# A windowed-attention block on one Trainium2 core: ScalarE's copy ahead of its exponential, GpSimd's LayerNorm steps a slot earlier

## The diff under test

ScalarE's body: in each slot the copy of turned probabilities (of k-2) comes first, then the exponential (of k-1); it was the other way round. GpSimd: the four powers and two scalings of the next LayerNorm move from slots 0, 1 and 2 to slots 7 (of the batch before), 0 and 1; the sums move from slot 6 to 5, the centring from 7 to 6. VectorE's two halves of statistics move from slots 4 and 5 to 3 and 4. SyncE's wait before the residual loads asks for one addition less (x2_ok at 2n - 1 instead of 2n).

```diff
@@ sync, body(n, more)
-                wait(sp, x2_ok, 2 * n)
+                wait(sp, x2_ok, 2 * n - 1)
@@ gpsimd
             front_centre(1, x_second[:, :].rearrange("p (g c) -> p g c", c=C))
+            front_root(0, 0)
+            front_root(0, 1)
...
                     if k == 0 and not last:
+                        front_root(1, 0)
+                        front_root(1, 1)
+                    if k == 1 and not last:
+                        front_scale(n + 1, 0)
+                        front_scale(n + 1, 1)
+                    if k == 5 and more:
+                        front_sums(n + 2)
+                    if k == 6 and more:
+                        front_centre(n + 2)
+                    if k == 7 and more:
                         front_root(0, 0)
                         front_root(0, 1)
-                    if k == 1 and not last:
-                        front_root(1, 0)
-                        front_root(1, 1)
-                    if k == 2 and not last:
-                        front_scale(n + 1, 0)
-                        front_scale(n + 1, 1)
-                    if k == 6 and more:
-                        front_sums(n + 2)
-                    if k == 7 and more:
-                        front_centre(n + 2)
@@ scalar, body(n, first, last)
+                    if not (first and k < 2):
+
+                        wait(act, probs_turned, s0 + k - 1)
+                        probs_t_out()
                     if not (first and k == 0):
                         exp_of(s0 + k - 1, (k - 1) % QUADS)
-                    if not (first and k < 2):
-
-                        wait(act, probs_turned, s0 + k - 1)
-                        probs_t_out()
@@ vector, body(n, first, last, more)
-                    if more and k in (4, 5):
-                        stats_front(n + 2, k - 4)
+                    if more and k in (3, 4):
+                        stats_front(n + 2, k - 3)
```

More of the change, by code:

```diff
@@ L808, in body @@
                 for k in range(QUADS):
-                    if not (first and k == 0):
-                        exp_of(s0 + k - 1, (k - 1) % QUADS)
                     if not (first and k < 2):
@@ L814, in body @@
                         probs_t_out()
+                    if not (first and k == 0):
+                        exp_of(s0 + k - 1, (k - 1) % QUADS)
                     if k == 0:
```

## What the kernel has to compute

```python
h   = layernorm(x, norm1_g, norm1_b)                  # over the 48 channels
hw  = windows(h)                                      # 1024 windows of 8 x 8 = 64 tokens
q, k, v = split(hw @ qkv_w + qkv_b)                   # 3 heads of 16
att = softmax((q * 16**-0.5) @ k.T + rel_bias)        # 64 x 64 per window and head
x   = x + unwindow((att @ v) @ proj_w + proj_b)
out = x + gelu(layernorm(x, norm2_g, norm2_b) @ fc1_w + fc1_b) @ fc2_w + fc2_b
```

## The kernel as it stood

| | us |
|---|---|
| median of 3 runs | 1110.33 |
| lowest and highest | 1105.14, 1111.57 |
| the profiled execution | 1109.31 |
| its span, first to last instruction | 1107.5 |
| busy: PE, VectorE, GpSimd, ScalarE | 1052.1, 800.1, 757.8, 710.7 |

### Its profile

The page is one execution under the profiler, slowest core; times in us unless marked ns, Lnnn a source line. Parts: engine busy times, 40 slices in busy tenths (PEclk is TensorE's granted clock), DMA queues, the critical chain, the costliest instruction groups (busy, mean ns, idle before and its releaser), DMA issues.

```text
span 1107.5 us, 26440 instructions
## 1 busy us (share of the span) xinstructions
PE 1052.1 (95%) x7366; PEld 924.5 (83%) x7366; DVE 800.1 (72%) x2301; ACT 710.7 (64%) x1347; POOL 757.8 (68%) x1174
## 2 busy tenths in 40 slices
PE   2899999999999999999999999998899999999997
PEld 0688888888888888888888888887699999999997
DVE  4667767777777777677777777767477777777773
ACT  1556676666766667666666666665466766666674
POOL 5367765667655677656776667764578888888881
PEclk9989999999999999999999999999699999999999
DMA  1001110001110011100111001100011111111111
GB/s 43 27 16 36 38 36 32 28 32 41 35 35 28 28 43 34 36 28 28 43 35 37 28 28 39 35 25 15 15 29 43 43 43 43 43 43 43 40 40 48
DMA packets 24807, 38.25 MB, mean 35 GB/s; under 512 B 4119, under 2 KB 20698, under 8 KB 24794
## 3 DMA queue, kind: packets, MB, share of 16 engines
q1 hardware_dynamic: 24722, 37.90, 10.9%
q10 hardware_dynamic: 72, 0.20, 0.0%
HBM read 25.50 MB, written 12.58 MB: 34 GB/s over the span
## 4 chain that ended last, share of the span: by engine, by line
issue 34%; PE 32%; POOL 29%; DVE 2%; POOLq 1%; ACT 1%; DMA 1%; ACTq 0%; DVEq 0%
PE scores_ps L594 15%; POOL rstd L377 11%; POOL lowered L464 6%; PE x_ps L587 5%; PE x_ps L581 4%; POOL centred L373 4%; POOL normed L383 3%; PE x_ps L571 3%; PE scores_ps L539 1%; PE mixed_ps L554 1%; POOL small L365 1%; DMA x_in<-in_x 1%; POOL small L359 1%; POOL small L368 1%; POOL small L364 1%
## 5 line engine op out<-in xcount | busy, mean ns | idle before, releaser
L464 POOL TENSOR_TENSOR lowered<-biased,row_top 128x384 f32<-128x384 f32 x256 | 212.1, 829 | 264.1 <-DVE row_top L980 263.6
L787 ACT ACTIVATE probs<-lowered 128x384 f32<-128x384 f32 x256 | 134.3, 525 | 180.7 <-POOL lowered L464 179.8
L377 POOL TENSOR_TENSOR rstd<-small,minus_half 128x4 f32<-128x4 f32 (+1 forms) x160 | 242.9, 1530 | 0.0
L554 PEld LDWEIGHTS mixed_ps<-v_blocks,probs_t 128*128 128x128 f32 x1536 | 196.0, 193 | 44.7 <-ACT probs_t L768 24.4
L539 PE MATMUL scores_ps<-k_blocks,q_blocks 96*128 96x192 f32 x1024 | 225.9, 344 | 1.6 <-DVE q_blocks L968 1.6
L554 PE MATMUL mixed_ps<-v_blocks,probs_t 128*128 128x66 f32 x1536 | 209.4, 273 | 7.8 <-ACT probs_t L768 3.4
L976 DVE TENSOR_TENSOR biased<-scores_ps,pos 128x384 f32<-128x384 f32 x256 | 142.2, 555 | 83.1 <-PE scores_ps L539 79.1
L594 PEld LDWEIGHTS scores_ps<-wfc,hidden 128*128 128x128 f32 x1536 | 181.0, 192 | 6.2 <-issue 0.5
L594 PE MATMUL scores_ps<-wfc,hidden 128*128 128x96 f32 x1536 | 179.9, 274 | 0.3 <-ACT heads_t L803 0.3
L768 ACT ACTIVATE probs_t<-probs_t_ps 128x384 f32<-128x384 f32 x256 | 125.0, 488 | 82.3 <-PE probs_t_ps L546 80.4
L539 PEld LDWEIGHTS scores_ps<-k_blocks,q_blocks 96*128 96x128 f32 x1024 | 163.8, 193 | 4.3 <-DVE q_blocks L968 2.1
(11 more groups left out here) (100 smaller groups left out, 1615.1 us busy)
## 6 DMA issues: line engine op xcount, KB each, us to landing
x<-in_x SPq DMA_DIRECT2D x128, 96.0 KB
out<-x SPq DMA_DIRECT2D x128, 96.0 KB
x_in<-in_x SPq DMA_DIRECT2D x244, 48.0 KB
x_second<-in_x SPq DMA_DIRECT2D x8, 48.0 KB
x_in<-in_x ACTq DMA_DIRECT2D x4, 48.0 KB
pos_in<-in_L_conv_rel_bias_table SPq DMA_DIRECT2D x8, 10.6 KB
wproj<-in_L_conv_proj_w SPq DMA_DIRECT2D x6, 3.0 KB
wfc_in<-in_L_conv_fc_w SPq DMA_DIRECT2D x2, 36.0 KB
```

What stands on the lines that cost most here:

```text
L377: pool.tensor_tensor(rstd[:, groups], small[:, 7, groups], minus_half[:, groups], ALU.pow).then_inc(step, 1)
L464: pool.tensor_tensor(lowered[:, k % 2, :, :], biased[:, k % 2, :, :], broadcast(row_top[:, k % 2, :], 2, TOK), ALU.subtract).then_inc(lowe ...
L554: mm = pe.matmul(mixed_ps[:, at:at + MIX], probs_t[:, h, :], v_blocks[:, part, u, h, :], start=True, stop=True)
L787: act.activation(probs[:, k % 2, :, :, :].rearrange("p h a t -> p a h t"), lowered[:, k % 2, :, :].rearrange("p (a h) t -> p a h t", a=2), ...
```

## On the chip

Run time went down by 1.4%.

The changed kernel takes 1094.44 us (median of 5 runs, 1094.05 to 1095.25) against 1110.33. The ratio is 0.9858, with a 95% interval of 0.9841 to 0.9876: faster by 1.4%. The profiled execution took 1095.25 us, its span is 1093.5, 14.0 under that of before. The forecast was 1108.5 us and no measurable change, so the prediction was wrong. The kernel before varies more from execution to execution than the changed one: in 23 recorded executions, six with a mean granted clock of 0.990 or 0.991 took 1105.5 to 1107.3 us, and 17 with 0.985 to 0.988 took 1108.1 to 1112.5; its profiled execution (1109.31) is one of the latter.

What follows compares the result with a forecast made beforehand. TensorE's slot times in 29 equal batches were taken as the bound. Batches +1.5, first batch -1.7 and -1.6 (clock), last batch zero: -1.8 us, 1107.5 against the profiled 1109.3, 1108.5 in medians; range 1097 to 1121.

Steps and rivals of the forecast that it cites:

- The bound and the wait for normed: Slot 3: TensorE really waits 0.85 us a batch for GpSimd's normed tile; moving GpSimd one slot earlier saves it all.
- Who waits for the later copies: Heads in slot 3 wait 0.47 us for k_blocks, Q projection in slot 5 0.50 for tokens_t; slot 7 gains 0.07.
- What an exp adds in a packed queue: ScalarE, copy first: one exp delays the slot's other copies by 0.50 us, bounds 0.43 and 0.68.
- the batch sum +0.05: Equal batches: -0.38 in slot 3, +0.50 in slot 5, -0.07 in slot 7; +1.5 us over 30 batches.
- First batches: Batch 0: slots 3, 5 and 6 sum to -1.7 us; half of the half-clock stretch's 3.3 us saved, -1.6.
- Statistics and loads at no cost: VectorE, slots 3 and 4: moved statistics wait 0.4 us for x_in, at zero cost, with 0.75 us of room.
- Rival 2: x_in lands late; each further microsecond is one per batch, 1 us beyond gives 1140 us; chance 0.08.
- Last batch: The second LayerNorm's normed sets the moment and GpSimd's chain there is untouched: zero, give or take 2 us.
- rival 3: Inserted exp is hidden in one of the two chains (1095 us) or both (1081 us); chance 0.10.
- Rival 4: exp at 0.43 us, half-speed stretches of first and last batch mostly gone: 1099 us; chance 0.08.
- Rival 1: exp costs 0.68 us, so tokens_t's copies and k_blocks slip by it: 1121 us; chance 0.12.
- Rival 5: Copies first pays only where a mixing waited for one, which matmuls hardly did; already in the forecast.

Runs made afterwards that it cites:

- experiment 1: Changed kernel with ScalarE's old order (exp, then the copy) in every slot: 1079.13 us, ratio 0.9723 to the kernel before.
- experiment 3: Changed kernel with exp ahead of the copy in slots 2 and 4 alone, copy first in the other six: 1074.1 us, ratio 0.9681.
- experiment 9: Kernel before with GpSimd's steps moved and nothing else: 1102.7 us, ratio 0.9944.
- experiment 10: Kernel before with GpSimd's steps moved and the laxer wait of the residual loads, no other edit: 1081.52 us, ratio 0.9748.
- experiment 11: Changed kernel with exp ahead of the copy in slot 2 alone: 1085.8 us.
- experiment 12: Changed kernel with exp ahead of the copy in slot 4 alone: 1083.88 us.
- experiment 4: Changed kernel with a second, unread exponential into a spare tile ahead of each, and a wait for an earlier exponential: 1132.76 us (one run).
- experiment 2: Kernel before with ScalarE's order changed (copy, then exp) and nothing else: 1118.15 us, ratio 1.0079.
- experiment 7: Changed kernel with the statistics back in slots 4 and 5 in every batch: 1096.39 us.
- experiment 8: Changed kernel with the statistics back in slots 4 and 5 in batch 0 alone: 1097.28 us.
- experiment 5: Kernel before with the statistics moved to slots 3 and 4 and nothing else: 1271.35 us (one run).
- experiment 6: Changed kernel with the residual loads' wait as before (x2_ok at 2n): 1255.73 us (one run).

## Review

### Why the prediction was wrong, step by step

- **The bound and the wait for normed (0.85 us a batch): right.** Slot 3 falls to 2.96 where ScalarE doesn't delay it (experiments 1, 3, 9, 10 and 11); forecast were 2.98.
- **Who waits for the later copies: right in kind.** k_blocks before the heads and tokens_t before the Q projection, and no other: both waits are in the rows, each goes with exp first in its own slot (experiments 11, 12), and both together are the 20 us.
- **The failed step is the size of that delay, in "What an exp adds in a packed queue: [...] I take 0.50".** It is 0.41, measured directly in experiment 4 (0.42 and 0.41) and in each batch of the changed kernel. I had taken the middle between starts of 0.43 and 0.55. Both were starts of the copy of turned probabilities behind an exp. The change puts another instruction behind exp, k_blocks or tokens_t, and there the distance is 0.41. What makes it 0.55 at some copies no run here shows. By an estimate, the rule of the Trainium skill (page "ScalarE: Activation LUTs", section "What ACT_TABLE_LOAD costs"), which I had weighed and set aside, gives 0.41 for this instruction: the trace agrees with it. Over two delays and 29 batches this size alone is 5 us of the 14 by which the span came out under the forecast.
- **A second size in the same step:** I added 0.11 for the heads' weight load after k_blocks end. In the row the heads' matmul starts 0.05 behind the copies (408.47 to 408.52), with nothing for the load, so the heads are delayed by 0.27 and not 0.47: 3 us over the batches. Slot 7 gave 0.11 instead of 0.07, and 0.15 in the mean: 2 us.
- By these sizes the batch sum +0.05 becomes +0.05 - 0.18 (two exps of 0.41) - 0.11 - 0.04 = -0.28; measured were -0.26 in the batch shown and -0.30 in the mean. A near cancellation had made the sign hang on a tenth of a microsecond, which 30 batches multiply. The range should have reached lower: its lower bound for an exp was 0.43, above the measured 0.41.
- **First batches: right in kind, too small.** Forecast -3.3, measured -6.0. In batch 0, slot 3 gave 0.96 (forecast 1.0), slot 5 cost 0.41 (0.5) and slot 6 gave 1.29 (1.2). The stretch at half clock (56.2 to 62.9) is gone, which is 3.3 where I counted half. Slot 1 of batch 0 gave 0.91 that I hadn't named, and that isn't the edits' doing: it took 2.99 before and 2.08 in the changed kernel, but 2.99 and 2.98 again in experiments 11 and 12, which have the same code there. The rest nearly cancels: batch 1 gains 0.54 in slot 3 and loses 0.94 in slot 4.
- **What ends the stretch at half clock isn't settled.** It is there with the order alone (experiment 2) and absent in the profiled executions of experiments 7 and 8, where the statistics are in their old slots in batch 0. It may come and go with the same code, as the two groups of times of the kernel before and of experiment 10 suggest. The mean granted clock of whole executions says which kernels are prone to it. With the statistics moved it is 0.989 or more in 21 of 22 executions (the changed kernel and experiments 1, 3, 4, 11, 12; experiments 5 and 6, with their long waits, are left out). With the statistics of batch 0 in their old slots it is 0.988 or less in 33 of 45 (the kernel before and experiments 2, 7, 8, 9, 10). So the statistics' place goes with it. But such a mean doesn't say where the clock was low, and no run here changes one stall of batch 0 at a time. The 3.3 us are a gain over the profiled execution of before, not over each one.
- **Statistics and loads at no cost: right in the 29 equal batches**, where the wait of 0.43 is the forecast 0.4 and no slot grows; x_in is issued 0.2 behind the end of centring (forecast 0.3). Batch 1, which I hadn't looked at, loses 0.94 in slot 4. Experiments 5, 6 and 9 show how much hangs on it: without the laxer wait the same edit costs over 160 us. Rival 2 had its mechanism right. Its 30 us for each microsecond was too little in experiment 6, since behind those waits part of the work ran at half clock.
- **Last batch: zero, right** (350.3 against 349.8). Its slots 3 to 5 take 12.33 us in both kernels: what slots 3 and 4 gain (1.97), the wait for the second LayerNorm's normed in slot 5 takes back (3.48 us instead of 1.73, and more at half clock).
- **The rivals:** rival 3 gave 1095 for one delay hidden, and the time came out there by luck, since its mechanism isn't there: both delays are. Rival 4 was nearest (a smaller exp, the start's slow stretch gone). Its exp was still too large at 0.43 and it kept the weight load; and its 4 us from the last batch's slow stretch didn't come, since the granted clock is 0.50 there in the changed kernel too (762 to 774). Rival 1's sum, 1110.3 + 12 - 2, is 1120.3 and not 1121. Rival 5 holds: earlier copies alone bought 0.11 to 0.15 a batch, in slot 7. The waits view of before has four matmul waits for probs_t after all (3.4 us in sum, 2.2 of them in the last batch), which the prediction's "on weight loads alone" passed over.

### What to carry to other kernels

Moving an instruction from idle time to just behind the event that everything waits for costs its time, less the slack that the next link has, in every slot where that link is on the chain (0.27 and 0.40 of 0.41 here): ask per slot, not per loop, which of two orders is right. Here the mixed order beats both by 5 and 20 us. Where two large terms nearly cancel, take each from rows in which the same kind of instruction follows, or run the instruction twice and read its price (experiment 4), and let the range follow how often the term is multiplied. An edit that seems worth nothing can be what makes another one pay: the laxer wait for the residual loads takes GpSimd's move from 8 us to 29.

### What the runs showed of the hardware

Waits of 3.1 us on TensorE, one in each of 28 batches, cost almost twice their own length: 86.8 us of waits, and 74 more of the 161 with a granted clock of 0.89 over the stretch (experiment 6). Waits of about 0.3 to 0.4 us a batch, as in the changed kernel, left the clock at 1.00 for all 665 us.

In a full ScalarE queue, a 128x384 exponential took 0.41 to 0.42 us from its start to the start of the next instruction, though its own row says 0.51 (experiment 4). Behind a semaphore wait, a matmul's recorded start is that of its weight load (both 408.52 in the changed kernel); in a queue without waits it stands 0.10 behind the load (400.56 and 400.66 for the same heads in experiment 1).
